# Softmax denominators turned in PSUM, and new hand-written orders for all five queues of an attention-and-FFN kernel

## The chip, the cores and the metric

The kernel runs on the 8 cores of one Trainium2 chip. Each core takes two of the 16 batch entries and reads its own copy of the weights; the cores exchange nothing. The metric is the device time in microseconds of the slowest core. Five engines of a core work from queues of their own, in fixed order: PE (TensorE, matmuls), DVE (VectorE), ACT (ScalarE), POOL (GpSimd) and SP (SyncE, which issues the transfers here). They wait for each other with semaphores.

## The reference

A gated cross-attention block and a gated feed-forward block with one of eight small LoRA experts per row, both with residuals, in float32. Cut to what matters:

```python
def _xattn(x, context, mask, Wq, Wkv, Wo, bo):        # H = 16 heads of 64
    q, (k, v) = heads(x @ Wq), heads(split(context @ Wkv))
    sim = einsum('bhid,bhjd->bhij', q, k) * 64 ** -0.5
    sim = clip(where(mask, sim, -big), -5.0, 5.0)
    out = einsum('bhij,bhjd->bhid', softmax(sim), v)
    return merge_heads(out) @ Wo + bo
def _ffn(x, ...):                                     # 8 experts, rank 4
    top1 = argmax(softmax(x @ gate_W.T + gate_b))
    base = x @ wi_W.T + wi_b
    out = sum over i of (top1 == i) * (relu(base + x @ lora_A[i].T @ lora_B[i].T) @ wo_W.T + wo_b)
    return out
x = x + tanh(g_xattn) * _xattn(layernorm(x), ctx, mask, ...)
x = x + tanh(g_ffn) * _ffn(layernorm(x), ...)
```

x and the context are 16 x 256 x 256, the inner width is 1024, the FFN width 1024.

## The kernel before, in words

Every matrix product is done in three matmul passes on parts of the operands: each float32 operand is split into a rounded `hi` part and a remainder `lo`, and hi*hi, hi*lo and lo*hi are summed in PSUM. ACT writes `hi` (line 512, one helper for all), DVE (line 792) or POOL subtracts to get `lo`. The weights come in pieces (4 of `wq` and `wk`, 2 of `wv`, `wo`, `wi`, `wf` and `lora`, one of `gate`); each piece is loaded by SP, split once, and used for both batch entries.

Per batch entry: `x` is normalised (statistics and scaling on DVE, the power -0.5 on POOL), turned by PE (`xT`), and projected. `q` and `k` have four groups (two head pairs each), `v` four pieces. There are eight head pairs: for pair p, `scores p` (line 640) writes the scores of both heads to `s_ps[p % 2]`; `clip p` (DVE, line 902) clips and masks them into `exp_s`; `probs p` on ACT (lines 527, 528) takes the exponential twice, once rounded, once exact; `probs p` on POOL (line 488) makes the remainder; `apply p` (line 660) multiplies with `v`. Beside each head's 64 value columns stand 64 columns of ones, so the bank `o_ps[p % 2]` holds, for the first head, values in partitions 0 to 63 and denominators in 64 to 127, and for the second head the other way round.

Normalisation of a pair, before: `den p` on ACT copies the two denominator halves to `o_raw` in the partitions where the values lie (lines 534, 535). `norm p` on DVE (lines 822 to 830) transposes that in blocks of 32, takes the reciprocal of one column per block, transposes the reciprocals back over 32 columns each, and multiplies the two halves of values. `o` on ACT and POOL then splits two pairs at a time, and `wo` (line 721) projects. The second normalisation, the gate, the choice of the expert (`choose`, DVE), `up`, `add_lora` and `y` (line 783) follow.

What sets the order of the work is five lists written out in the file, one for each queue (`TENSOR_ORDER` to `SYNC_ORDER`). An entry such as `norm 1.3` names a step, the batch entry and the number within it. The code of a queue goes through its list and issues each step's waits and instructions. `fill` in PE's list is two matmuls on the identity into `o_ps[1]` that nobody reads; eleven more of them stand at the start. `hi:` and `lo:` steps split a piece of a weight. The two general PSUM banks `g_ps` are given in turn, in the order of PE's list; a step that takes a bank waits until the step before it on that bank has been read.

Of the kernel before, what the change touches and what calls it, by code (L numbers as in the profile page):

```python
# [24 lines left out]

SCALAR_ORDER = (
# [9 lines left out]

VECTOR_ORDER = (
# [10 lines left out]

GPSIMD_ORDER = (
# [5 lines left out]

SYNC_ORDER = (
# [3 lines left out]


def in_order(text):

# [8 lines left out]
def gated_cross_attention_and_lora_ffn(nc, x, ctxT, small, Wq, Wk, Wv, Wo, gateA, wiT, woT, lora_rows, out):  # L72
# [30 lines left out]
    with ExitStack() as ctx:  # L103
# [249 lines left out]
        def piece_of(src, i):  # L353

            return src[i:i + 1, :, :].rearrange("a p n -> p (a n)")
# [682 lines left out]
```

## Time and profile before

| | |
|---|---|
| time, median of 3 runs | 136.86 us (136.79 to 136.93) |
| profiled execution | 137.7 us, slowest span 135.9 us (core 2), spans of the others 134.3 to 135.0 |
| busy, core 2 | PE 125.9 us (93%), PEld 117.3, DVE 99.9 (73%), ACT 84.7 (62%), POOL 76.1 (56%) |
| instructions, core 2 | PE 1014, DVE 210, ACT 135, POOL 64 |
| chain that ended last | PE 68%, POOL 9%, DMA 6%, ACT 5% |
| transfers | 9.39 MB, nearly all SP's queue |

The busy shares are means over the whole span, and a matmul's end is modelled, so a PE that is shown busy may still have small gaps. PEld is PE's loading of weights, which overlaps the matmuls. "Granted clock" is the share of TensorE's full 2.4 GHz that was granted; the lower level, 1.2 GHz, shows as 0.5. Times within the span count from the first instruction of that core.

### The profile page before, as it was taken

How to read it: one execution, taken by the hardware profiler on the slowest of the kernel's cores; microseconds unless marked ns; L12 is line 12 of the kernel's file. 1: busy time of each engine (PE TensorE's matmuls, PEld its weight loads, DVE VectorE, ACT ScalarE, POOL GpSimd, SP SyncE). 2: the span in 40 equal slices, each digit the busy share in tenths (PEclk: the TensorE clock that was granted, in tenths of full speed). 3: DMA queues.
4: the chain of work that ended last, by engine and by line, in shares of the span. 5: the costliest groups of instructions: out<-in, count | busy, mean ns of one | idle time of the engine just before them, and what ended most of it. 6: DMA issues, size and time to landing. Idle time of an engine off the chain costs nothing.

```text
span 135.9 us, 2685 instructions; the slowest of 8 cores (134.3 to 135.9 us)
## 1 busy us (share of the span) xinstructions
PE 125.9 (93%) x1014; PEld 117.3 (86%) x1014; DVE 99.9 (73%) x210; ACT 84.7 (62%) x135; POOL 76.1 (56%) x64
## 2 busy tenths in 40 slices
PE   5994999999999999999999999698969998989992
PEld 5993988888899999989999998498959998979991
DVE  0362689886899999989799999987999468251711
ACT  3117574959978999998966975759893410111500
POOL 3233573666399677899949885976992303200000
PEclk9999689999999999999999999999999999999999
DMA  3889993334900000000005300000000000110011
GB/s 116 180 244 303 323 319 153 93 139 19 341 33 0 2 5 0 0 0 5 0 14 220 78 4 0 0 0 0 7 0 0 0 5 0 39 39 0 5 39 39
DMA packets 4332, 9.39 MB, mean 69 GB/s; under 512 B 608, under 2 KB 1120, under 8 KB 4320
## 3 DMA queue, kind: packets, MB, share of 16 engines
q1 hardware_dynamic: 4320, 9.22, 22.4%
q8 instruction: 8, 0.13, 0.4%
q14 instruction: 4, 0.03, 0.1%
HBM read 8.70 MB, written 0.52 MB: 68 GB/s over the span
## 4 chain that ended last, share of the span: by engine, by line
PE 68%; POOL 9%; DMA 6%; ACT 5%; issue 4%; DVE 4%; SPq 1%; DVEq 0%; POOLq 0%
PE o_ps L660 14%; PE g_ps L692 8%; PE s_ps L640 8%; PE g_ps L706 7%; PE g_ps L677 7%; PE g_ps L783 6%; DMA w_buf<-in_Wv 6%; PE s_ps L721 5%; PE s_ps L763 4%; PE g_ps L721 4%; POOL probs_lo_part L488 4%; PE g_ps L763 2%; POOL oT_lo L469 2%; POOL wi_lo L463 2%; ACT v_hi L512 1%
## 5 line engine op out<-in xcount | busy, mean ns | idle before, releaser
L488 POOL TENSOR_TENSOR probs_lo_part<-exp_s,probs_hi_part 128x1024 fp32r<-128x1024 f32 (+1 forms) x16 | 37.7, 2361 | 12.1 <-ACT exp_s L528 12.1
L902 DVE SCALAR_TENSOR_TENSOR exp_s<-s_ps,bound 128x1024 f32<-128x1024 f32 x16 | 19.4, 1221 | 1.5 <-PE s_ps L640 1.3
L527 ACT ACTIVATE probs_hi_part<-exp_s 128x1024 fp32r<-128x1024 f32 x16 | 16.9, 1056 | 2.5 <-DVE exp_s L902 2.4
L528 ACT ACTIVATE exp_s<-exp_s 128x1024 f32<-128x1024 f32 x16 | 16.8, 1047 | 0.0
L469 POOL TENSOR_TENSOR oT_lo<-o_raw,oT_hi 128x512 fp32r<-128x512 f32 x8 | 10.4, 1304 | 6.3 <-ACT oT_hi L512 6.3
L660 PE MATMUL o_ps<-probs_lo_part,v_hi 128*128 128x256 f32 x64 | 10.5, 287 | 1.2 <-POOL probs_lo_part L488 1.1
L660 PE MATMUL o_ps<-probs_hi_part,v_hi 128*128 128x256 f32 x64 | 10.7, 290 | 0.0
L660 PEld LDWEIGHTS o_ps<-probs_lo_part,v_hi 128*128 128x128 f32 x64 | 8.8, 191 | 1.7 <-POOL probs_lo_part L488 1.5
L660 PE MATMUL o_ps<-probs_hi_part,v_lo 128*128 128x256 f32 x64 | 10.2, 282 | 0.0
L660 PEld LDWEIGHTS o_ps<-probs_hi_part,v_hi 128*128 128x128 f32 x64 | 8.7, 189 | 0.8
L660 PEld LDWEIGHTS o_ps<-probs_hi_part,v_lo 128*128 128x128 f32 x64 | 8.8, 190 | 0.0
L640 PE MATMUL s_ps<-qT_hi,kT_hi 64*128 64x256 f32 x64 | 8.1, 321 | 0.0
L783 PE MATMUL g_ps<-wf_hi,inter_hi 128*128 128x256 f32 x32 | 7.9, 285 | 0.0
L456 POOL TENSOR_TENSOR rstd<-var_eps,neg_half 128x2 f32<-128x2 f32 x4 | 2.8, 697 | 9.0 <-DVE var_eps L805 8.8
L783 PE MATMUL g_ps<-wf_lo,inter_hi 128*128 128x256 f32 x32 | 7.8, 283 | 0.0
L534 ACT ACTIVATE o_raw<-o_ps 64x256 f32<-64x256 f32 x16 | 6.1, 381 | 2.8 <-PE o_ps L660 1.4
L792 DVE TENSOR_TENSOR kT_lo<-g_ps,kT_hi 128x512 fp32r<-128x512 f32 x8 | 6.1, 767 | 2.1 <-ACT kT_hi L512 2.1
L822 DVE STREAM_TRANSPOSE den_T<-o_raw 128x256 f32<-128x256 f32 x16 | 7.0, 438 | 0.9 <-ACT o_raw L535 0.7
L826 DVE STREAM_TRANSPOSE o_raw<-den_inv 128x256 f32<-128x256 f32 x16 | 7.1, 446 | 0.6
L512 ACT ACTIVATE qT_hi<-g_ps 128x512 fp32r<-128x512 f32 x8 | 4.8, 596 | 3.9 <-PE g_ps L677 3.6
L677 PE MATMUL g_ps<-xT_hi,wq_hi 128*128 128x256 f32 x32 | 5.4, 289 | 1.8 <-DVE xT_lo L792 1.8
L829 DVE TENSOR_TENSOR o_raw<-o_ps,o_raw 64x256 f32<-64x256 f32 x16 | 6.7, 417 | 0.5
(176 smaller groups left out, 359.8 us busy)
## 6 DMA issues: line engine op xcount, KB each, us to landing
w_buf<-in_Wk SPq DMA_DIRECT2D x4, 256.0 KB, 8.6
w_buf<-in_Wv SPq DMA_DIRECT2D x2, 512.0 KB, 9.2
w_buf<-in_Wq SPq DMA_DIRECT2D x4, 256.0 KB, 9.0
w_buf<-in_Wo SPq DMA_DIRECT2D x2, 512.0 KB, 9.3
w_buf<-in_woT SPq DMA_DIRECT2D x2, 512.0 KB, 5.7
w_buf<-in_wiT SPq DMA_DIRECT2D x2, 512.0 KB, 4.2
x_in<-in_x SPq DMA_DIRECT2D x3, 256.0 KB, 3.4
c_in<-in_ctxT SPq DMA_DIRECT2D x2, 256.0 KB, 4.0
```

Of the source, the lines that this page charges most:

```text
L469: pool.tensor_tensor(oT[1][:, 2 * k:2 * k + 2, :], o_raw[:, s:s + 2, :], as_f32(oT[0][:, 2 * k:2 * k + 2, :]), ALU.subtract).then_inc(o_lo, 1)
L488: pool.tensor_tensor(lo, exp_s[:, k % 2, heads, :, :], as_f32(hi), ALU.subtract) \
L527: act.activation(probs[0][:, k % 2, :, :, :], c, ACT.Exp, scale=SCALE).then_inc(exp_hi, 1)
L528: act.activation(c, c, ACT.Exp, scale=SCALE).then_inc(exp_done, 1)
L640: last = pe.matmul(s_ps[a][:, h, j, :], kT[kp][rows, slot, a, keys], qT[qp][rows, slot, a, :], start=j == 0 and n == 0, stop=j == JC - 1 a ...
L660: last = pe.matmul(o_ps[k % 2][:, h, :], v[vp][:, j, k, h:h + 2, :].rearrange("k a d -> k (a d)"), probs[pp][:, k % 2, h, j, :], start=n = ...
L677: last = pe.matmul(ps[:, T * a:T * a + T], wq[wp][:, c, cols], xT[xp][:, c, :], start=n == a == c == 0, stop=n == 2 and a == 1 and c == KC ...
L692: last = pe.matmul(ps[:, M * a:M * a + M], wk[wp][:, c, cols], cT[xp][:, c, :], start=n == a == c == 0, stop=n == 2 and a == 1 and c == KC ...
L706: last = pe.matmul(ps[:, :], cT[xp][:, c, 128 * j:128 * j + 128], wv[wp][:, c, HALF * half:HALF * half + HALF], start=n == c == 0, stop=n ...
L721: last = pe.matmul(ps[:, 0:D], oT[op][:, c, 128 * k:128 * k + 128], wo[wp][:, c, :], start=n == c == wp == 0, stop=n == 1 and c == NP - 1)
L783: last = pe.matmul(ps[:, 0:D], inter[ip][:, f, 128 * k:128 * k + 128], wf[wp][:, f, :], start=n == f == wp == 0, stop=n == 1 and f == FC - 1)
L902: last = dve.scalar_tensor_tensor(exp_s[:, k % 2, :, :, :].rearrange("p h j t -> p (h j) t"), s_ps[k % 2][:, :, :, :].rearrange("p h j t - ...
```

## The change

Three things are changed. The denominators are no longer copied by ACT: DVE transposes the whole PSUM bank (both heads, values and denominators) into `den_T`, now twice as wide, takes the reciprocals of each head's denominators in the partitions where they come out (64 to 127 for the first head, 0 to 63 for the second), spreads them into a new tile `inv`, and multiplies the values with `inv` read from the other half of the partitions. The `den` steps of ACT's list and their semaphore go; the wait for `o_lo`, which frees the slot of `o_raw`, goes from `den` to `norm`. All five lists are written anew. Three pieces of work move between DVE and POOL: the last `probs` remainder of the second entry, of which DVE made half, `lo:wf 0.1` and one piece of `wq` go to POOL, while the first piece of `wk` goes to POOL and the second to DVE. PE has three `fill` steps in place of six.

```diff
 VECTOR_ORDER = (
-    "choose 0.0, clip 1.6, norm 1.4, clip 1.7, norm 1.5, probs 1.7, up 0.0, up 0.1, norm 1.6, norm 1.7, "
-    "lo:wf 0.1, x2 1.0, x2_stats 1.0, up 0.2, x2 1.1, x2_stats 1.1, up 0.3, x2_norm 1.0, y 0.0, x2T 1.0, y 0.1, "
+    "choose 0.0, clip 1.6, norm 1.4, clip 1.7, up 0.0, norm 1.5, up 0.1, norm 1.6, norm 1.7, up 0.2, x2 1.0, "
+    "up 0.3, x2_stats 1.0, x2 1.1, x2_stats 1.1, x2_norm 1.0, y 0.0, x2T 1.0, y 0.1, choose 1.0, up 1.0, up 1.1, "
...
-        den_T = sb("den_T", [128, T])
+        den_T = sb("den_T", [128, 2, T])
         den_inv = sb("den_inv", [128, T // 32])
+        inv = sb("inv", [128, T])
...
-                elif what == "den":
-
-                    wait(act, pv_mm, b, k)
-                    wait(act, o_lo, b, k // 2 - 2)
-                    slot = k % 4
-                    act.activation(o_raw[0:64, slot, :], o_ps[k % 2][64:128, 0, :], ACT.Copy)
-                    act.activation(o_raw[64:128, slot, :], o_ps[k % 2][0:64, 1, :], ACT.Copy) \
-                        .then_inc(den_copied, 1)
...
                 slot = p % 4
-                wait(dve, den_copied, b, p)
+                wait(dve, pv_mm, b, p)
+                wait(dve, o_lo, b, p // 2 - 2)
...
-                dve.transpose(den_T[:, :], o_raw[:, slot, :]).then_inc(den_turned, 1)
+                dve.transpose(den_T[:, :, :].rearrange("p h t -> p (h t)"),
+                              o_ps[p % 2][:, :, :].rearrange("p h t -> p (h t)")).then_inc(den_turned, 1)
                 wait(dve, den_turned, b, p)
-                dve.reciprocal(den_inv[:, :], den_T[:, 0:T:32]).then_inc(inverted, 1)
+                dve.reciprocal(den_inv[64:128, :], den_T[64:128, 0, 0:T:32])
+                dve.reciprocal(den_inv[0:64, :], den_T[0:64, 1, 0:T:32]).then_inc(inverted, 1)
                 wait(dve, inverted, b, p)
-                dve.transpose(o_raw[:, slot, :].rearrange("p (a b) -> p a b", b=32),
+                dve.transpose(inv[:, :].rearrange("p (a b) -> p a b", b=32),
                               den_inv[:, :, None].to_broadcast([128, T // 32, 32])).then_inc(inv_spread, 1)
                 wait(dve, inv_spread, b, p)
-                dve.tensor_tensor(o_raw[0:64, slot, :], o_ps[p % 2][0:64, 0, :], o_raw[0:64, slot, :], ALU.mult)
-                dve.tensor_tensor(o_raw[64:128, slot, :], o_ps[p % 2][64:128, 1, :], o_raw[64:128, slot, :],
+                dve.tensor_tensor(o_raw[0:64, slot, :], o_ps[p % 2][0:64, 0, :], inv[64:128, :], ALU.mult)
+                dve.tensor_tensor(o_raw[64:128, slot, :], o_ps[p % 2][64:128, 1, :], inv[0:64, :],
                                   ALU.mult).then_inc(o_normed, 1)
```

One normalisation in DVE's queue, before:

```order
L822 STREAM_TRANSPOSE den_T<-o_raw 128x256
L824 RECIPROCAL den_inv<-den_T 128x8
L826 STREAM_TRANSPOSE o_raw<-den_inv 128x256
L829 TENSOR_TENSOR o_raw<-o_ps,o_raw 64x256
L830 TENSOR_TENSOR o_raw<-o_ps,o_raw 64x256
```

The same in the changed kernel:

```order
L815 STREAM_TRANSPOSE den_T<-o_ps 128x512
L818 RECIPROCAL den_inv<-den_T 64x8
L819 RECIPROCAL den_inv<-den_T 64x8
L821 STREAM_TRANSPOSE inv<-den_inv 128x256
L824 TENSOR_TENSOR o_raw<-o_ps,inv 64x256
L825 TENSOR_TENSOR o_raw<-o_ps,inv 64x256
```

Five instructions became six; the first is twice as long and reads PSUM. The head of DVE's queue, from behind the normalised `x` to the first clip (`exp_s`), before:

```order
L792 TENSOR_TENSOR wk_lo<-w_buf,wk_hi 128x2x256
L792 TENSOR_TENSOR xT_lo<-g_ps,xT_hi 128x512
L792 TENSOR_TENSOR wv_lo<-w_buf,wv_hi 128x2x512
L792 TENSOR_TENSOR kT_lo<-g_ps,kT_hi 128x512
L792 TENSOR_TENSOR qT_lo<-g_ps,qT_hi 128x512
L792 TENSOR_TENSOR wv_lo<-w_buf,wv_hi 128x2x512
L792 TENSOR_TENSOR v_lo<-g_ps,v_hi 128x4x2x64
L792 TENSOR_TENSOR wq_lo<-w_buf,wq_hi 128x2x256
L893 TENSOR_SCALAR bound<-rows_in 128x2x2 x2
L792 TENSOR_TENSOR kT_lo<-g_ps,kT_hi 128x512
L902 SCALAR_TENSOR_TENSOR exp_s<-s_ps,bound 128x1024
```

The same stretch of the changed kernel's queue:

```order
L783 TENSOR_TENSOR kT_lo<-g_ps,kT_hi 128x512
L783 TENSOR_TENSOR wk_lo<-w_buf,wk_hi 128x2x256
L783 TENSOR_TENSOR xT_lo<-g_ps,xT_hi 128x512
L783 TENSOR_TENSOR wq_lo<-w_buf,wq_hi 128x2x256
L783 TENSOR_TENSOR kT_lo<-g_ps,kT_hi 128x512
L783 TENSOR_TENSOR wv_lo<-w_buf,wv_hi 128x2x512
L783 TENSOR_TENSOR qT_lo<-g_ps,qT_hi 128x512
L783 TENSOR_TENSOR wq_lo<-w_buf,wq_hi 128x2x256
L888 TENSOR_SCALAR bound<-rows_in 128x2x2 x2
L783 TENSOR_TENSOR v_lo<-g_ps,v_hi 128x4x2x64
L897 SCALAR_TENSOR_TENSOR exp_s<-s_ps,bound 128x1024
```

Two splits of `k`, two of `wq` and the bounds now stand ahead of the first `v_lo`, and the second `wv_lo` has gone behind the clip. POOL's queue late in the second batch entry, from the first remainder behind `wi_lo`, before:

```order
L488 TENSOR_TENSOR probs_lo_part<-exp_s,probs_hi_part 128x1024
L469 TENSOR_TENSOR oT_lo<-o_raw,oT_hi 128x512
L488 TENSOR_TENSOR probs_lo_part<-exp_s,probs_hi_part 128x1024
L469 TENSOR_TENSOR oT_lo<-o_raw,oT_hi 128x512
L495 TENSOR_TENSOR x_in<-x_in,rows_in 128x512
L488 TENSOR_TENSOR probs_lo_part<-exp_s,probs_hi_part 128x1024
L488 TENSOR_TENSOR probs_lo_part<-exp_s,probs_hi_part 128x512
L469 TENSOR_TENSOR oT_lo<-o_raw,oT_hi 128x512 x2
```

The same in the changed kernel:

```order
L487 TENSOR_TENSOR probs_lo_part<-exp_s,probs_hi_part 128x1024 x3
L468 TENSOR_TENSOR oT_lo<-o_raw,oT_hi 128x512
L487 TENSOR_TENSOR probs_lo_part<-exp_s,probs_hi_part 128x1024
L462 TENSOR_TENSOR wf_lo<-w_buf,wf_hi 128x1024
L468 TENSOR_TENSOR oT_lo<-o_raw,oT_hi 128x512 x2
L494 TENSOR_TENSOR x_in<-x_in,rows_in 128x512
```

Three remainders now stand together, the last is whole, the second half of `wf` follows it, and the residual (`x_in`) comes after the last `oT_lo`.

## Rows read from the trace of the kernel before

**Rows 1.** The page, first part: busy us, share of the span, instructions.

```profile
PE 125.9 (93%) x1014; PEld 117.3 (86%) x1014; DVE 99.9 (73%) x210; ACT 84.7 (62%) x135; POOL 76.1 (56%) x64
```

**Rows 2.** Spans and mean granted clock of two cores.

```profile
core 0: 134.9 us, clock 1.000
...
core 2: 135.9 us, clock 0.987
```

**Rows 3.** A stretch of core 0: length; busy PE, PEld, DVE, ACT, POOL; clock, DMA.

```profile
40.00:80.00 40.00, 40.00 (x344) 37.93 (x346) 37.58 (x74) 35.42 (x55) 33.19 (x17) 1.00 0.11 28
```

**Rows 4.** A stretch of core 0, DVE alone: length, busy (instructions).

```profile
17.14:105.03 87.89, 79.99 (x164) 1.00 0.18 54
```

**Rows 5.** DVE's waits there: us in total, times, longest.

```profile
DVE kT_lo L792 <- ACT kT_hi L512: 2.5, 4, 0.9
DVE exp_s L902 <- PE s_ps L640: 1.3, 2, 1.2
DVE den_T L822 <- ACT o_raw L535: 0.8, 2, 0.7
DVE v_lo L792 <- ACT v_hi L512: 0.3, 1, 0.3
```

**Rows 6.** Core 0, DVE in time, one normalisation: start us, duration us, what.

```profile
76.79 0.43 DVE L822 STREAM_TRANSPOSE den_T<-o_raw 128x256 f32<-128x256 f32 x1
77.26 0.20 DVE L824 RECIPROCAL den_inv<-den_T 128x8 f32<-128x8 f32 x1
77.50 0.45 DVE L826 STREAM_TRANSPOSE o_raw<-den_inv 128x256 f32<-128x256 f32 x1
77.97 0.42 DVE L829 TENSOR_TENSOR o_raw<-o_ps,o_raw 64x256 f32<-64x256 f32 x1
78.40 0.43 DVE L830 TENSOR_TENSOR o_raw<-o_ps,o_raw 64x256 f32<-64x256 f32 x1
78.86 0.48 DVE L950 SCALAR_TENSOR_TENSOR x<-g_ps,tgate,x 128x256 f32<-128x256 f32 x1
```

**Rows 7.** Core 0, DVE groups by line: busy us, mean ns, idle before.

```profile
L829 DVE TENSOR_TENSOR o_raw<-o_ps,o_raw 64x256 f32<-64x256 f32 x16 | 6.7, 416 | 0.5
...
L792 DVE TENSOR_TENSOR qT_lo<-g_ps,qT_hi 128x512 fp32r<-128x512 f32 x7 | 4.8, 680 | 0.0
```

**Rows 8.** Core 0, DVE in time, instructions that move, and two casts.

```profile
17.74 1.18 DVE L792 TENSOR_TENSOR wq_lo<-w_buf,wq_hi 128x512 fp32r<-128x512 f32 x1
...
20.34 1.22 DVE L902 SCALAR_TENSOR_TENSOR exp_s<-s_ps,bound 128x1024 f32<-128x1024 f32 x1
...
22.08 1.74 DVE L792 TENSOR_TENSOR wk_lo<-w_buf,wk_hi 128x512 fp32r<-128x512 f32 x1
...
90.84 0.20 DVE L862 CAST down_s<-x2n 128x64 fp32r<-128x64 f32 x1
90.95 0.19 DVE L863 CAST down_s<-x2n 128x64 fp32r<-128x64 f32 x1
...
98.60 0.80 DVE L792 TENSOR_TENSOR probs_lo_part<-exp_s,probs_hi_part 128x512 fp32r<-128x512 f32 x1
```

**Rows 9.** Core 0, ACT groups by line: the denominator copies, first half.

```profile
L534 ACT ACTIVATE o_raw<-o_ps 64x256 f32<-64x256 f32 x16 | 6.1, 382 | 2.8 <-PE o_ps L660 1.4 <-POOL oT_lo L469 1.0
```

**Rows 10.** Core 0, ACT in time: splits that wait for transfers.

```profile
6.93 0.63 ACT L512 ACTIVATE wk_hi<-w_buf 128x512 fp32r<-128x512 f32 x1 [2.79 <-DMA w_buf<-in_Wk]
9.87 1.06 ACT L512 ACTIVATE wv_hi<-w_buf 128x1024 fp32r<-128x1024 f32 x1 [2.31 <-DMA w_buf<-in_Wv]
```

**Rows 11.** A stretch of core 0, all engines; the last number is GB/s.

```profile
10.00:17.00 7.00, 4.81 (x33) 4.14 (x32) 4.21 (x5) 5.62 (x10) 3.62 (x3) 1.00 0.95 298
```

**Rows 12.** Core 0, the chain that ended last: start us, us, what.

```profile
104.47 3.29 PE s_ps L721 x24
107.76 0.24 PE g_ps L771 x2
108.00 2.89 PE s_ps L721 x24
```

**Rows 13.** Core 0, PE's waits: us in total, times, longest.

```profile
PE g_ps L742 <- ACT c_in L512: 0.6, 1, 0.6
```

More of the change, by code:

```diff
@@ L225, in gated_cross_attention_and_lora_ffn @@
         exp_done = event("exp_done", NP)
-        den_copied = event("den_copied", NP)
         o_hi = event("o_hi", NG)
@@ L347, in wait_bank @@
                 wait(pe, FREES[before[-1][0]], *before[-1][1:])
-        gate_buf = den_T[:, 0:KC * GA].rearrange("p (k n) -> p k n", k=KC)
+        gate_buf = den_T[:, 0, 0:KC * GA].rearrange("p (k n) -> p k n", k=KC)
         lora_buf = [t[:, :, :].rearrange("p i d -> p (i d)") for t in (x2[0], x2n[0])]
@@ L378, in gated_cross_attention_and_lora_ffn @@
             "wo": [chunks_piece(wo, Wo, i, w_buf[6 + i]) for i in range(2)],
-            "gate": [(piece_of(gateA, 0), den_T[:, 0:KC * GA], gate_buf, [part[:, :, :] for part in gate_w])],
+            "gate": [(piece_of(gateA, 0), den_T[:, 0, 0:KC * GA], gate_buf, [part[:, :, :] for part in gate_w])],
             "wi": [columns_piece(wi, wiT, i, w_buf[i][:, :]) for i in range(2)],
```

67 rows, old and new, of tables (GPSIMD_ORDER, SCALAR_ORDER, SYNC_ORDER, TENSOR_ORDER) are left out of this document.

## The prediction

> **What bounds the kernel now.** I read the page's first part, the spans of the cores, then one undisturbed core by stretches, its waits, and its instructions in order of time. The page seems to say that TensorE is the bound: PE is busy 93% of the span, VectorE (DVE) only 73% [rows 1]. That share is a mean over stages. Core 2, which the page shows, ran part of its second stretch at the lower of the two clock levels (0.987 mean granted) and took 135.9 us; core 0 kept the upper one and took 134.9 us [rows 2]. I therefore work on core 0. Between 40 and 80 us all of PE's 40.00 us are busy, and DVE has 37.58, ACT 35.42, POOL 33.19 [rows 3]. From the first `v_lo` of DVE (17.14 us) to the end of the last normalisation (105.03 us) DVE is busy 79.99 of 87.89 us [rows 4]. Of the 7.9 us between, the waits listed for DVE's instructions in this stretch make 4.9, with a few tenths for `xT` 5.1 [rows 5]; the rest, 2.8 us, are gaps of a few hundredths inside chains of dependent instructions, as in the five instructions of one normalisation, which follow each other at once [rows 6]. So over 88 us DVE has 5.1 us in which it could do more. PE and DVE are both the bound, and a change that adds work to DVE has no cover for it.
>
> **The change part by part.**
>
> *Normalisation on DVE.* There are 16, all inside the stretch. One takes 2.07 us from its first transpose to the instruction behind it [rows 6]. After the change the first transpose reads both heads of the PSUM bank, 512 elements per partition in place of 256. The slope per element is read from two DVE forms: 128x512 takes 680 ns, 64x256 takes 416 [rows 7], so 264/256 = 1.03 ns, and 256 more elements cost 0.26 us. The trace has no transpose out of PSUM. Its bounds are 0.1 us less (a PSUM source cheaper by a quarter than the SBUF source of 0.43) and 0.5 more (the length doubles the whole 0.43); I take 0.26, as the 680 ns row itself reads PSUM. The Trainium skill, "VectorE: DVE Perf Modes", section on the TRN2 errata, gives PSUM sources a larger fixed cost than SBUF sources (120 against 58 cycles at 0.96 GHz): by it the estimate is 65 ns more for each transpose, 16 x 65 ns = 1.0 us over all. The only sign here is against it, since the PSUM-fed 680 ns row is no slower than the SBUF-fed 128x512 forms, but those have two inputs.
>
> The reciprocal becomes two, of 64 partitions each, over the same 8 elements. The second costs between 0.11 us, the spacing of two casts on the same partitions, which overlap [rows 8], and 0.20, the whole duration [rows 6]. The two multiplications of one normalisation work on lower and upper halves as the two reciprocals will, and they don't overlap at all: 0.42 long, 0.43 apart [rows 6]. I take 0.21. The skill's rule speaks against the change here too (same page, section on two Vector instructions with no wait between them): an instruction whose start partition lies in another quadrant than its predecessor's is held until all earlier ones finished. The trace's multiplications agree; no run so far shows it for reciprocals. The multiplications keep shape and count, with one operand from the other half of the partitions: nothing in the trace prices that, bounds 0 and 0.1 each, I take 0. Sum: 16 x (0.26 + 0.21) = +7.6 us on DVE.
>
> *Copies on ACT.* Both copies of each of the 16 pairs go: 32 x 0.38 = 12.2 us [rows 9]. ACT is not the bound, so this is worth only what DVE waited for ACT: 2.5 (`kT_lo`), 0.8 (`den_T`), 0.3 (`v_lo`) and the few tenths of `xT_lo` [rows 5]. With a seventh of its work gone ACT should answer sooner. I keep 1.0 of those 3.8, and the 1.3 for `s_ps`, which is PE's. The new order adds a place: ACT does both exponentials of the first pair ahead of the second `q`, so DVE meets that `q` late; for it I put 0.5. Waits become 2.8, a gain of 2.3 us; the bounds are 0.8 (all for ACT and more gone) and 5.1 (none gone).
>
> *Work moved off DVE or ahead of the stretch.* From the new queue of DVE: the second `wq_lo`, the bounds and the second `kT_lo` now stand before the first `v_lo`; before, they took from 17.74 to 20.34, 2.6 us of the stretch [rows 8]. The half of the last `probs` (0.80) goes to POOL whole, and one more `wq_lo` goes there, about 0.7. The `wk_lo` of 1.74 us, which ran beside POOL's split of the same form, should take the 0.68 of its shape: 1.1. A `wv_lo` moves into the stretch: 128x1024, 1.2 by the clip of that shape [rows 7, 8]. Net -2.6 - 0.8 - 0.7 - 1.1 + 1.2 = -4.0 us. Bounds: -2.9 if `wk_lo` keeps its 1.74, and -4.5 if a split more is lighter. The second half of `wf_lo` also goes to POOL, 2.4 us behind its last `probs`; it stood after the stretch on DVE, and hides on POOL behind the last two normalisations, each over 2 us; uncovered it would cost those 2.4.
>
> *The head.* What sets the start of the stretch is when weights land. ACT's split of the third transfer of 256 KB could start at 6.93 and that of the next 512 KB at 9.87 [rows 10]; from 10 us on the transfers run at 298 GB/s [rows 11], that is 512 KB in 1.76 us. In SP's new queue `wv` comes after seven quarters of a megabyte, so it lands near 9.87 + 1.76 = 11.6. Behind it in queue order: `wv_hi` 1.06, `kT_hi` 0.59, then DVE's `kT_lo` 0.6, `wv_lo` 1.2, `qT_lo` 0.6, `wq_lo` 0.6, the bounds 0.3: about 16.5 in place of 17.14, -0.6 us. Bounds: 15.5 (the landing of 9.87 kept) and 17.6 (the bounds collide with POOL). TensorE's earlier `k` and the shorter run of filling matmuls win nothing beyond this, as DVE, not PE, is late. The projections, whose operands DVE splits, wait there as before.
>
> *Middle and tail.* PE's pairs of scores now stand together in more places; PE has slack then, so 0. After the last normalisation: the first `wo` of the second batch took 3.29 us against 2.89 of the second, with 0.24 of `add_lora` between [rows 12]; the new order has `add_lora` ahead of both, while DVE still normalises, and one wait for the last `oT` stays. That is 0.6. The wait of 0.6 us for `gateT` [rows 13] is filled by `up 1.0`: 0.5. Together -1.1, bounds 0 and -1.4.
>
> *Sum.* +7.6 - 2.3 - 4.0 - 0.6 - 1.1 = -0.4 us: 134.9 becomes 134.5 on an undisturbed core. The profiled execution took 137.7 for a slowest span of 135.9, 1.8 around it; core 0 with the same 1.8 makes 136.7, 0.2 under the median of 136.86. So 136.86 - 0.4 = 136.5 us, with +/-1.0 for this case alone (135.5 to 137.5).
>
> **The rivals.** *A: DVE's waits nearly vanish.* For it speaks that 3.8 of the 5.1 us end with ACT [rows 5]; against, that a queue in fixed order meets new late places. With 0.8 left in place of 2.8, and the head at its lower bound (-1.0), 136.5 - 3.0 = 133.5; with half of that, 135.0, which I take for it. *B, on the other side: the waits stay, with another name.* Place: DVE's new first transpose, which waits for PE's `apply` itself and, from the fifth pair on, for POOL's `oT_lo`. In the old order a copy on ACT took up that wait; now DVE stands, and the clips and splits queued behind it with it, and PE, ACT and POOL wait for those. Price: waits of 5.1 and not 2.8, 136.5 + 2.3 = 138.8. It decides the sign once more than 3.2 us of waits remain. For it: all three engines are above 33 of 40 us busy [rows 3]. *C: the transpose out of PSUM has the larger fixed cost.* 1.0 us more: 137.5. The errata section named above is its ground. *D: the chip doesn't see the change*, as PE is the bound of 40 to 80 and only the tail is won: -1.1, 135.8; its time lies in my own range, and DVE's rows speak against it.
>
> **How the numbers follow.** Forecast 0.45 (D in it), A 0.22, B 0.23, C 0.10. A measurement of this kernel tells 0.2%, 0.27 us, from no change: 136.59 to 137.13 is "same". Of the forecast's 0.45 I put 0.27 below, 0.16 inside, 0.02 above. Faster 0.27 + 0.22 = 0.49, same 0.16, slower 0.02 + 0.23 + 0.10 = 0.35. The range reaches half-way into A and up to B: 134.6 to 138.8; the forecast's own is 135.5 to 137.5.
>
> **What would show it.** Right: the transpose of 128x512 near 0.70 us, normalisations 2.5 us apart, DVE from its first `v_lo` to the last normalisation still without more than 3 us of waits, starting near 16.5, that end near 105.4, gate without a wait. Wrong: a transpose of 1 us or more (then 137.5 and up); long waits of DVE for `o_ps` (B); PE with no wait on DVE between 30 and 80 us (A or D); a lower clock on several cores in the head, where the fills were.

## The result and the profile after

The changed kernel takes 140.48 us, median of 4 runs (139.80 to 141.63). The kernel before, run beside it on the same chip, takes 136.9 (136.79 to 138.18). The ratio is 1.025, 95% interval 1.016 to 1.034: slower, though whether by more than 2% is not decided. Here and below, runs that cores at a lower clock made clearly longer than the kernel's others are left out of medians and ratios. The forecast was 136.5 with a range of 134.6 to 138.8, so the time lies 1.7 us above the upper end.

The profiled execution took 139.8 us. Its eight cores took 137.2 to 138.0, all at the upper clock level, so core 0 stands against core 0 of before: 138.0 against 134.9 [rows 2], 3.1 us more where 0.4 less was forecast. The page of the changed kernel, first part, and by engine the chain that ended last:

```profile
PE 123.6 (90%) x1002; PEld 113.7 (82%) x1002; DVE 103.7 (75%) x224; ACT 73.0 (53%) x103; POOL 78.5 (57%) x65
...
DVE 42%; PE 33%; issue 10%; ACT 4%; DMA 4%; POOL 3%; SPq 1%; DVEq 0%; ACTq 0%
```

ACT lost the 12 us of copies and DVE gained 4 us [rows 1]. The chain tells more than the shares: before, 68% of it was PE; now DVE has the largest part, 42%. The stretch from the first `v_lo` to the end of the last normalisation, core 0, DVE alone (length, busy), and DVE's waits in it (total, times, longest), which answer to [rows 4] and [rows 5]:

```profile
16.61:108.56 91.95, 84.97 (x174) 1.00 0.20 53
```

```profile
DVE qT_lo L783 <- ACT qT_hi L511: 1.6, 3, 0.7
DVE v_lo L783 <- ACT v_hi L511: 1.4, 2, 0.7
DVE kT_lo L783 <- ACT kT_hi L511: 0.5, 1, 0.5
DVE exp_s L897 <- PE o_ps L651: 0.5, 2, 0.3
```

The stretch starts 0.5 us earlier and ends 3.5 us later. (The other cores agree: on those at the upper clock it begins at 16.45 to 17.27 us before and at 15.93 to 16.66 after, and its length is 87.9 and 91.9 us on each of them.) DVE is busy 5.0 us more (84.97 against 79.99) and idle 0.9 us less (6.98 against 7.90). Of the wait for ACT's copies nothing is left, but DVE now waits for ACT's `qT_hi` and `v_hi`. One normalisation in time (start us, duration us), which answers to [rows 6]:

```profile
45.17 0.71 DVE L815 STREAM_TRANSPOSE den_T<-o_ps 128x512 f32<-128x512 f32 x1
45.91 0.20 DVE L818 RECIPROCAL den_inv<-den_T 64x8 f32<-64x8 f32 x1
46.12 0.20 DVE L819 RECIPROCAL den_inv<-den_T 64x8 f32<-64x8 f32 x1
46.35 0.45 DVE L821 STREAM_TRANSPOSE inv<-den_inv 128x256 f32<-128x256 f32 x1
46.83 0.42 DVE L824 TENSOR_TENSOR o_raw<-o_ps,inv 64x256 f32<-64x256 f32 x1
47.26 0.43 DVE L825 TENSOR_TENSOR o_raw<-o_ps,inv 64x256 f32<-64x256 f32 x1
47.72 0.72 DVE L815 STREAM_TRANSPOSE den_T<-o_ps 128x512 f32<-128x512 f32 x1
```

47.72 - 45.17 = 2.55 us, against 2.07. What else DVE pays shows in two places where POOL works beside it. DVE and POOL of the changed kernel, core 0, first in the head, then at the second layer normalisation:

```profile
23.83 1.50 DVE L783 TENSOR_TENSOR wk_lo<-w_buf,wk_hi 128x512 fp32r<-128x512 f32 x1
...
83.78 1.45 DVE L801 TENSOR_SCALAR x2n<-x,moments,rstd 128x256 f32<-128x256 f32 x2
```

```profile
23.48 1.30 POOL L462 TENSOR_TENSOR wk_lo<-w_buf,wk_hi 128x512 fp32r<-128x512 f32 x1
24.74 1.75 POOL L462 TENSOR_TENSOR wq_lo<-w_buf,wq_hi 128x512 fp32r<-128x512 f32 x1
...
83.46 1.30 POOL L468 TENSOR_TENSOR oT_lo<-o_raw,oT_hi 128x512 fp32r<-128x512 f32 x1
```

`wk_lo` still takes 1.50 us, not the 0.68 of its shape, and `x2n` takes 1.45 since `o 1.0` moved ahead of `x2_bias` in POOL's list, so that POOL's `oT_lo` now runs beside it.

Behind the stretch, what PE and DVE wait for first, and DVE's later wait for the gate (what ended the wait stands in brackets):

```profile
109.33 0.39 PE L712 MATMUL s_ps<-wo_hi,oT_hi 128*128 128x256 f32 x1 [0.90 <-ACT oT_hi L511]
```

```profile
111.89 0.48 DVE L945 SCALAR_TENSOR_TENSOR x_in<-s_ps,tgate,x_in 128x256 f32<-128x256 f32 x1 [2.61 <-POOL x_in L494]
...
123.66 0.17 DVE L832 TENSOR_TENSOR logits<-g_ps,rows_in 128x16 f32<-128x16 f32 x1 [2.19 <-PE g_ps L733]
```

From the last normalisation to the end of the span it takes 138.00 - 108.56 = 29.44 us, against 134.90 - 105.03 = 29.87.

### The profile page after: what moved, and what is told of

It reads as the page before. It is cut to its first block, busy times and chain, and to the rows that moved or that the text cites. A ratio compares the mean times of both kernels' runs of the same rounds, so it can differ in the third digit from the quotient of the medians.

```text
span 138.0 us, 2643 instructions; the slowest of 8 cores (137.2 to 138.0 us)
## 1 busy us (share of the span) xinstructions
PE 123.6 (90%) x1002; PEld 113.7 (82%) x1002; DVE 103.7 (75%) x224; ACT 73.0 (53%) x103; POOL 78.5 (57%) x65
## 4 chain that ended last, share of the span: by engine, by line
DVE 42%; PE 33%; issue 10%; ACT 4%; DMA 4%; POOL 3%; SPq 1%; DVEq 0%; ACTq 0%
DVE den_T L815 7%; DVE exp_s L897 7%; PE g_ps L774 6%; PE g_ps L668 6%; DVE inv L821 5%; DVE o_raw L825 5%; PE g_ps L697 5%; PE s_ps L754 4%; DMA x_in<-in_x 4%; PE s_ps L712 4%; PE o_ps L651 3%; DVE den_inv L819 2%; PE g_ps L683 2%; DVE den_inv L818 2%; DVE v_lo L783 2%
## 5 line engine op out<-in xcount | busy, mean ns | idle before, releaser
L487 POOL TENSOR_TENSOR probs_lo_part<-exp_s,probs_hi_part 128x1024 fp32r<-128x1024 f32 x16 | 38.4, 2406 | 17.1 <-ACT exp_s L527 17.1
L815 DVE STREAM_TRANSPOSE den_T<-o_ps 128x512 f32<-128x512 f32 x16 | 11.3, 708 | 0.1
L511 ACT ACTIVATE oT_hi<-o_raw 128x512 fp32r<-128x512 f32 x8 | 5.0, 628 | 10.3 <-DVE o_raw L825 10.3
L787 DVE BATCH_NORM_STATS2 stats<-x_in 128x6 f32<-128x256 f32 x6 | 2.4, 419 | 7.5 <-DMA x_in<-in_x 7.5
L821 DVE STREAM_TRANSPOSE inv<-den_inv 128x256 f32<-128x256 f32 x16 | 7.1, 446 | 0.5
L631 PEld LDWEIGHTS s_ps<-qT_hi,kT_hi 64*128 64x128 f32 x64 | 5.1, 185 | 2.9 <-issue 2.0
L462 POOL TENSOR_TENSOR wq_lo<-w_buf,wq_hi 128x512 fp32r<-128x512 f32 x2 | 3.0, 1523 | 7.6 <-ACT wq_hi L511 7.6
```

What stands on the lines that cost most here:

```text
L487: pool.tensor_tensor(lo, exp_s[:, k % 2, heads, :, :], as_f32(hi), ALU.subtract) \
L631: last = pe.matmul(s_ps[a][:, h, j, :], kT[kp][rows, slot, a, keys], qT[qp][rows, slot, a, :], start=j == 0 and n == 0, stop=j == JC - 1 a ...
L815: dve.transpose(den_T[:, :, :].rearrange("p h t -> p (h t)"), o_ps[p % 2][:, :, :].rearrange("p h t -> p (h t)")).then_inc(den_turned, 1)
L821: dve.transpose(inv[:, :].rearrange("p (a b) -> p a b", b=32), den_inv[:, :, None].to_broadcast([128, T // 32, 32])).then_inc(inv_spread, 1)
```

## The experiments

The theory: DVE alone is the bound of the changed kernel for 90 us, and what the new normalisation adds to it is paid one for one. The rival: the new orders cost the time, by late places they brought. Spans below are those of core 0 where nothing else is said.

**Orders alone.** The changed kernel's five lists with the old normalisation; in ACT's list the copy steps stand again:

```diff
-    "probs 0.1, k 0.2, v 0.3, hi:wo 0.0, hi:wo 0.1, probs 0.2, k 0.3, q 0.3, ctx 1.0, probs 0.3, xT 1.0, "
+    "probs 0.1, k 0.2, v 0.3, hi:wo 0.0, hi:wo 0.1, probs 0.2, k 0.3, den 0.0, q 0.3, den 0.1, ctx 1.0, probs "
```

> The new orders of all five queues with the old normalisation: ACT copies the denominators again (32 copies of 0.38 us, put behind the apply they belong to), DVE turns 128x256 out of SBUF. Theory 1 (VectorE alone is the bound of the changed kernel, and what the new normalisation added is paid one for one): the normalisation's pitch goes back from 2.55 to 2.07, 16 x 0.48 = 7.7 us less on DVE, of which waits for ACT's copies and TensorE's own work take back about half; core 0 from 138.0 to about 134 to 135, time 136 to 137, no slower than before. Rival (the new orders are what costs: new late places such as x2_norm beside POOL's oT_lo, the residual behind wf_lo): the loss stays without the new normalisation, time 139 or more.

Measured: 138.44 us, ratio 1.010 (1.005 to 1.015); core 0 took 135.5, core 3 at a clock of 0.988 took 137.0. The stretch of DVE and its waits:

```profile
16.30:106.17 89.87, 77.53 (x158) 1.00 0.19 54
```

```profile
DVE qT_lo L792 <- ACT qT_hi L512: 2.8, 4, 1.0
DVE v_lo L792 <- ACT v_hi L512: 2.1, 3, 0.7
DVE den_T L822 <- ACT o_raw L535: 1.8, 2, 1.6
```

Neither expectation fits whole. By core the orders alone cost 0.6 us. They take 2.5 us of work from DVE (79.99 to 77.53), and give back more: DVE is idle 12.3 us in place of 7.9, mostly for ACT, which still copies (where the copies stand was chosen by hand here).

**The normalisation alone.** The old lists, with the `den` steps taken out, and the new normalisation; a line of ACT's list:

```diff
-    "k 0.2, probs 0.1, tanh 0.0, hi:wo 0.0, v 0.3, hi:wo 0.1, probs 0.2, k 0.3, ctx 1.0, den 0.0, den 0.1, "
+    "0.2, probs 0.1, tanh 0.0, hi:wo 0.0, v 0.3, hi:wo 0.1, probs 0.2, k 0.3, ctx 1.0, q 0.3, xT 1.0, probs "
```

> The old orders of all queues (ACT's copy steps taken out) with the new normalisation. Theory 1: +7.7 us on DVE, less what DVE waited for ACT (3.8 us listed before, of which perhaps 2 to 3 goes): core 0 from 134.9 to 139.5 to 140.5, time 141 to 142.5, slower than the changed kernel, since the new orders take 2.4 us of work out of the stretch. Rival (the orders are what costs): the new normalisation alone stays near before, 137 to 138.

Measured: 145.24 us, ratio 1.060 (1.057 to 1.064). Core 2, at the upper clock throughout, took 141.4; its stretch:

```profile
16.69:111.52 94.83, 88.81 (x180) 1.00 0.19 50
```

DVE has 8.8 us more work than before, 1.4 more than the normalisations' 7.4 (1.1 of it in one scaling, shown in the last section), and 1.9 us less idle. Removing ACT's copies is worth some 1.9 in the old lists, a rough figure, as DVE's work differs. In the new ones it is worth more: at nearly the same work of DVE it stands idle 12.34 us with the copies and 7.64 without (the first kernel of the next experiment), so 4.7. So the lists belong to the new normalisation and make it 3.4 us cheaper (141.4, on that core, to 138.0). They don't make it cheap enough.

**The added cost taken away.** The first kernel leaves out the second head's half of the turn and one reciprocal, the second kernel only the reciprocal:

```diff
-                dve.transpose(den_T[:, :, :].rearrange("p h t -> p (h t)"),
-                              o_ps[p % 2][:, :, :].rearrange("p h t -> p (h t)")).then_inc(den_turned, 1)
+                dve.transpose(den_T[:, 0, :], o_ps[p % 2][:, 0, :]).then_inc(den_turned, 1)
...
-                dve.reciprocal(den_inv[64:128, :], den_T[64:128, 0, 0:T:32])
-                dve.reciprocal(den_inv[0:64, :], den_T[0:64, 1, 0:T:32]).then_inc(inverted, 1)
+                dve.reciprocal(den_inv[:, :], den_T[:, 0, 0:T:32]).then_inc(inverted, 1)
```

> The changed kernel with its cost on DVE taken back and nothing else: the first transpose reads only the first head's 256 columns of the PSUM bank and one reciprocal covers all 128 partitions, so the second head is scaled by wrong numbers. ACT still has no copies. Theory 1: DVE 7.7 us lighter, core 0 from 138.0 down to TensorE's own pace, 133 to 134, time 135 to 136. Rival (the orders or waits are what costs): falls by less than 2 us, time 138.5 or more.

> The changed kernel with one reciprocal of 128 partitions in place of two of 64 (the second head gets wrong inverses); the transpose of 512 columns stays. DVE is 16 x 0.21 = 3.4 us lighter. Theory 1, paid one for one: core 0 from 138.0 to 134.6 to 135.2, time about 137. Were DVE only partly the bound, about half of it: 138.8. Rival (orders cost): within 0.5 us of the changed kernel's 140.5.

Measured: 133.69 us, ratio 0.974 (0.968 to 0.981), core 0 130.4; and 138.40 us, ratio 1.010 (1.004 to 1.016), core 0 134.5. The stretch of the one and of the other kernel:

```profile
15.86:100.77 84.91, 77.27 (x158) 1.00 0.21 60
```

```profile
16.33:105.18 88.85, 81.88 (x158) 1.00 0.15 54
```

| core 0 | work taken from DVE | stretch | change | span | change |
|---|---|---|---|---|---|
| changed kernel | | 91.95 | | 138.0 | |
| one reciprocal less (16 x 0.21) | 3.4 | 88.85 | -3.1 | 134.5 | -3.5 |
| reciprocal and half the turn less (16 x 0.48) | 7.7 | 84.91 | -7.0 | 130.4 | -7.6 |

In both steps nine tenths of the work taken away come off the stretch: the theory holds nearly whole, and the rival falls as the main cause. The spans shrink by a little more, but part of that is chance: the stretch starts at 16.61, 16.33 and 15.86 us in these three traces, and nothing ahead of it was edited. By time the second kernel gains 2.1 us on the changed one, nearer to the half that its expectation names for a DVE that is only partly the bound; but in each of its runs that count, the slowest core had a clock of 0.987 or 0.988, so the stretch decides. The first kernel also shows that PE had slack left at 134.9: with the same matmuls, but for three `fill` steps, core 0 gets to 130.4. In its page, which shows its slowest core, the chain is PE's again:

```profile
PE 67%; DVE 13%; POOL 5%; DMA 4%; issue 4%; ACT 4%; SPq 1%; DVEq 0%; ACTq 0%
```

**What a turn and a reciprocal cost.** In odd pairs the turn reads SBUF, and both reciprocals work on partitions 64 to 127:

```diff
+                    dve.transpose(den_T2[:, :], den_T[:, :, :].rearrange("p h t -> p (h t)")).then_inc(den_turned, 1)
...
+                    dve.reciprocal(den_inv[64:128, :], den_T2[64:128, 0:T:32])
+                    dve.reciprocal(den_inv2[64:128, :], den_T2[64:128, T:2 * T:32]).then_inc(inverted, 1)
```

> The changed kernel with the odd pairs' normalisation altered: its transpose of 128x512 reads a buffer in SBUF in place of the PSUM bank, and both its reciprocals work on the same partitions 64 to 127 (the odd pairs' results are wrong). If PSUM sources carried the larger fixed cost, odd transposes would take some 0.06 us less than the even ones; if only the length counts, both about 0.71. If an instruction whose start partition lies elsewhere is held, the odd reciprocals start about 0.1 us apart and the even ones 0.21; if not, both 0.21.

Core 0 took 137.0. DVE's groups (busy us, mean ns), even pairs first, and an odd pair's reciprocals in time:

```profile
L818 DVE STREAM_TRANSPOSE den_T<-o_ps 128x512 f32<-128x512 f32 x8 | 5.7, 706 | 0.0
L821 DVE STREAM_TRANSPOSE den_T<-den_T 128x512 f32<-128x512 f32 x8 | 5.6, 705 | 0.1
```

```profile
38.21 0.20 DVE L827 RECIPROCAL den_inv<-den_T 64x8 f32<-64x8 f32 x1
38.33 0.16 DVE L828 RECIPROCAL den_inv<-den_T 64x8 f32<-64x8 f32 x1
```

706 and 705 ns: a turn out of PSUM costs what one out of SBUF costs, so rival C has no ground. By the Trainium skill, "VectorE: DVE Perf Modes", section on the TRN2 errata, the two would differ by 62 cycles (120 against 58); for this instruction they don't. The reciprocals start 0.12 us apart on the same partitions, and 0.21 apart on different ones (45.91 and 46.12 above). This agrees with the same page's section on two Vector instructions with no wait between them.

**Two turns in place of one long one,** so that one reciprocal does:

```diff
+                dve.transpose(den_T[64:128, 0, :], o_ps[p % 2][64:128, 0, :])
+                dve.transpose(den_T[0:64, 0, :], o_ps[p % 2][0:64, 1, :]).then_inc(den_turned, 1)
...
+                dve.reciprocal(den_inv[:, :], den_T[:, 0, 0:T:32]).then_inc(inverted, 1)
```

> The changed kernel with the turn of 128x512 replaced by two of 64x256 that write one buffer, so that one reciprocal of 128 partitions does. If a 64x256 transpose out of PSUM takes as long as a 64x256 multiplication (0.42, 0.43 apart), a normalisation takes 0.86 + 0.24 + the rest against 0.75 + 0.44 + the rest: 0.06 to 0.1 us less, 1.0 to 1.6 us over 16; core 0 136.5 to 137. If it takes 0.44 or more with a gap, no gain: 138.

Measured: 141.78 us, ratio 1.037 (1.030 to 1.043), core 0 138.4. One normalisation, up to its second transpose:

```profile
37.04 0.45 DVE L815 STREAM_TRANSPOSE den_T<-o_ps 64x256 f32<-64x256 f32 x1
37.50 0.44 DVE L816 STREAM_TRANSPOSE den_T<-o_ps 64x256 f32<-64x256 f32 x1
37.98 0.20 DVE L818 RECIPROCAL den_inv<-den_T 128x8 f32<-128x8 f32 x1
38.22 0.45 DVE L820 STREAM_TRANSPOSE inv<-den_inv 128x256 f32<-128x256 f32 x1
```

38.22 - 37.04 = 1.18 us, and 46.35 - 45.17 = 1.18 in the changed kernel. The reciprocal saved pays for the second start, no more.

**POOL's two places.** `o 1.0` goes behind `x2_bias` again, `residual 1.0` ahead of `lo:wf 0.1`:

```diff
-    "x2_rstd 0.0, o 1.0, x2_bias 0.0, lo:wi 0.1, probs 1.4, probs 1.5, probs 1.6, o 1.1, probs 1.7, lo:wf 0.1, "
-    "o 1.2, o 1.3, residual 1.0, x2_rstd 1.0, x2_bias 1.0")
+    "0.0, x2_bias 0.0, o 1.0, lo:wi 0.1, probs 1.4, probs 1.5, probs 1.6, o 1.1, probs 1.7, residual 1.0, "
+    "lo:wf 0.1, o 1.2, o 1.3, x2_rstd 1.0, x2_bias 1.0")
```

> The changed kernel with two steps of POOL moved: the third o of the first batch's second half goes behind x2_bias again, so that x2_norm on DVE runs without a POOL instruction beside it, and the second residual goes ahead of the last split of wf. Theory: x2_norm takes 0.73 in place of 1.45 and DVE's stretch gets 0.7 us shorter; the wait of 2.6 us for the residual goes but gives nothing back, since TensorE's wo was later anyway. Core 0 from 138.0 to 137.3. Rival (the residual's wait is on the path): 135 to 136. Rival (the order of o matters to wo): 138 or more.

Measured: 140.15 us, ratio 1.023 (1.017 to 1.030), core 0 137.0. DVE at the two places:

```profile
83.60 0.73 DVE L801 TENSOR_SCALAR x2n<-x,moments,rstd 128x256 f32<-128x256 f32 x2
...
110.41 0.48 DVE L945 SCALAR_TENSOR_TENSOR x_in<-s_ps,tgate,x_in 128x256 f32<-128x256 f32 x1 [2.04 <-PE s_ps L712]
```

`x2n` is back to 0.73, so it was POOL's `oT_lo` that doubled it; DVE's stretch (16.48 to 107.65) is 0.8 us shorter. The wait for POOL's residual is gone, and DVE stands for PE's `wo` instead; from the last normalisation to the end it is 29.35 us in place of 29.44. That 2.61 us wait was not on the path. By time the gain can't be told from none.

**The inverses by ACT.** ACT has 47% of the span free. If it makes the inverse as exp(-ln(d)), DVE keeps only the two multiplications:

```diff
+                    act.activation(inv[64:128, k % 2, :], o_ps[k % 2][64:128, 0, :], ACT.Ln)
+                    act.activation(inv[0:64, k % 2, :], o_ps[k % 2][0:64, 1, :], ACT.Ln).then_inc(ln_done, 1)
+                    wait(act, ln_done, b, k)
+                    act.activation(inv[:, k % 2, :], inv[:, k % 2, :], ACT.Exp, scale=-1.0).then_inc(inv_ready, 1)
```

> The new orders, and the inverses taken from DVE altogether: ACT computes ln of both heads' denominators out of PSUM (two of 64x256) and exp of minus that (128x256), about 1.2 us a pair; DVE keeps the two multiplications, 0.86 us of 2.55. Theory 1 (DVE alone is the bound): DVE 27 us lighter, ACT 19 heavier; the time falls until another engine sets it, core below 132, time 132 to 134. Rival (ACT's queue in fixed order becomes the bound, or its function tables must be switched at each pair): 138 and up, with ACT busy or idle behind table switches. The first orders-only run, where ACT's copies cost 4.7 us against the same orders without them, speaks for the rival in part.

Measured: 176.35 us, ratio 1.288 (1.280 to 1.296). The page's costliest groups hold the reason:

```profile
L530 ACT ACT_TABLE_LOAD x16 | 20.5, 1283 | 0.3
L533 ACT ACT_TABLE_LOAD x16 | 20.5, 1283 | 0.3
```

32 loads of a function table, 41 us of ACT, in front of every ln and of every exp behind it. The Trainium skill, "ScalarE: Activation LUTs", section "Table sets: the hidden batching unit", says that one set holds both functions; what was placed here by itself did not choose it. With that set loaded by hand:

```diff
+            table(0)
...
                     act.activation(tgate[:, :], gates[:, :], ACT.Tanh).then_inc(tanh_done, 1)
+                    table(6)
```

> As the run with ln and exp on ACT, but the function tables are loaded by hand, twice in all: one set with exp and tanh at the start, one with ln and exp behind the single tanh, which moves ahead of the third pair's exponentials. The 32 loads of 1.28 us (41 us of ACT) of that run go. Theory (DVE's work is what the changed kernel pays, and ACT has room for 19 us): core 0 130 to 133, time 132 to 135. Rival (a chain pair by pair through ACT's fixed queue, 1.2 us on ACT and then 0.86 on DVE behind whatever stands before it, is longer than the chain on DVE alone): 137 to 142, with DVE waiting on ACT's inverses.

Measured: 139.9 us, ratio 1.021 (1.016 to 1.027), core 0 135.9. The 41 us are gone, and DVE is busy only 59% of the span, but it waits (core 0):

```profile
DVE exp_s L897 <- PE o_ps L663: 5.3, 6, 1.8
DVE kT_lo L795 <- ACT kT_hi L511: 4.7, 5, 2.3
DVE o_raw L824 <- ACT inv L539: 4.5, 5, 2.8
```

Two of these waits end with ACT; the first ends with PE, whose `apply` stood 2.3 us for POOL's remainders. In the chain of the page ACT has 30%, after 4% in the changed kernel. This is the rival's mechanism, though what each wait costs was not tried by itself. So the load was shared, with ln for the odd pairs only (`LN` in the first kernel); the second kernel uses ACT's copies and the old normalisation for the odd pairs instead (`CP`):

```diff
+                if p in LN:
+                    wait(dve, inv_ready, b, LN.index(p))
...
+                if p in CP:
+                    wait(dve, den_copied, b, CP.index(p))
+                    dve.transpose(den_T[:, 0, :], o_raw[:, slot, :]).then_inc(den_turned, 1)
```

> Ln and exp on ACT for every odd pair only, the changed kernel's normalisation on DVE for every even one; one table of each kind loaded by hand, as in the run for all pairs. DVE 8 x 1.7 = 13.6 us lighter, ACT 9.6 heavier. Theory (DVE's work is what is paid, until another engine sets the end): below the run with all pairs if ACT is the bound there, core 0 130 to 132, time 132 to 134. Rival (waits for ACT's odd inverses hold DVE's queue and the even pairs behind them): 136 to 139.

> The new orders; odd pairs with ACT's copies and the old normalisation of 2.07, even pairs with the new one of 2.55. Between the changed kernel (core 138.0) and the orders-only run (135.2 to 135.5). If both costs are spread evenly over the pairs: 136.7. If ACT's copies cost only where ACT is crowded, and half of them find room: 134 to 135, time no slower than before.

Measured: ln for odd pairs 136.90 us, ratio 0.996 (0.992 to 1.001), core 0 133.0, no difference from before that can be told; copies for odd pairs 139.06, ratio 1.017 (1.010 to 1.024), core 0 136.5, between the two kernels that it mixes (138.0 and 135.5), as if both costs were spread evenly over the pairs.

Last, ln for odd pairs with POOL's two places (their diff stands above) and, in ACT's list, the last ln ahead of the third `up`:

```diff
-    "1.5, probs 1.7, up 0.1, up 0.2, den 1.7, o 1.2, up 0.3, o 1.3, x2T 1.0, gateT 1.0, downT 1.0, up 1.0, up "
+    "1.5, probs 1.7, up 0.1, den 1.7, up 0.2, o 1.2, up 0.3, o 1.3, x2T 1.0, gateT 1.0, downT 1.0, up 1.0, up "
```

> The kernel with ln and exp on ACT for odd pairs (core 0 at 133.0), with POOL's two steps at the places that made x2_norm 0.73 us (1.0 us of span in that run), and ACT's last ln ahead of its third up, as DVE waited 1.75 us for that inverse while ACT stood for TensorE. Theory: both are on the path, 0.5 to 1.0 and 0.4 to 0.9 us; core 0 131.3 to 132.2, time 135 to 136, faster than before by 0.7 to 1.4%. Rival (with DVE relieved TensorE sets the end, as its waits in that run were few): core 132.6 to 133, time 136.5 to 137, no difference from before.

Measured: 135.14 us beside 137.31 of before in the same session, ratio 0.985 (0.977 to 0.993): faster than before, where the changed kernel was slower, though whether by more than 2% is not decided. Core 0 took 132.6, against 134.9. The two edits did what they were made for, but little of it is left at the end: the stretch is 86.6 us on every core, against 87.5 in the run without them, and the part behind it grew from 29.55 to 30.13 on core 0: DVE's waits there, of which POOL's residual ended 2.8 us and PE's `wo` 0.9, now end with `wo` alone, 3.8 us in all. That is the rival's core time, and the spans of the eight cores overlap (132.5 to 133.3, against 132.6 to 133.8). By time the two kernels differ in the clock: the four runs counted here had no core below 0.997, while in six of the nine without the edits a core at 0.985 to 0.987 was the slowest. So that this kernel counts as faster and the other as no different is not shown to be the work of the two edits.

## Why the prediction was wrong

| step, core 0, us | forecast | measured |
|---|---|---|
| normalisation on DVE | +7.6 | +7.7 (16 x 0.48) |
| work moved off DVE | -4.0 | -2.4 |
| DVE's waits | -2.3 | -1.2 |
| head | -0.6 | -0.5 |
| tail | -1.1 | -0.4 |
| sum | -0.4 | +3.2 (span: +3.1) |

The measured column: DVE's busy time grew by 4.98 in the stretch; its turns and reciprocals account for +7.4 of that, so the moved work is -2.4. The 16 x 0.02 us of gaps that the sixth instruction brings make +7.4 into +7.7, and the idle time's -0.9 into -1.2.

- **The cost was right.** 0.71 for the turn (0.69 forecast), 0.20 + 0.21 for the reciprocals, nothing for the operand from the other half of the partitions. A price for a form that the trace did not hold came out of a slope between two forms that it did hold.
- **The work moved off DVE was mis-sized.** The step that said that `wk_lo` "should take the 0.68 of its shape" failed: beside POOL's splits it took 1.50, so 0.24 was saved and not 1.1. And the step did not ask what `o 1.0` ahead of `x2_bias` puts beside `x2_norm`: 0.72 us more, shown by moving it back. The two make the 1.6 us that the term fell short by, and put it outside its own bounds (-2.9 to -4.5). The rest came as forecast; the piece of `wq` that DVE took from POOL in exchange stands ahead of the stretch.
- **The waits were mis-sized.** The term kept 2.8 us, and the trace lists 4.0: the late `q` took 1.6 where 0.5 was allowed, and a late `v`, which had no term of its own, took 1.4. The orders-only run shows why this term could not be read off DVE's waits: in the new lists the copies cost 4.7 us of idle time, in the old ones some 1.9. What a wait is worth belongs to a list, not to a step.
- **The tail was mis-sized.** Of the 0.6 for `wo 1.0` only the 0.24 of `add_lora` [rows 12] can have come, as PE still waited 0.90 for the last `oT`. Of the 0.5 at the gate little is left: with `up 1.0` ahead of it DVE's wait for the gate grew from 1.4 to 2.2 us, and the choice of the expert, counted from the last normalisation, began 0.6 us later (15.1 against 14.5).
- **Three of the four gains fell short together.** The moved work and the tail were put near the better ends of their bounds, the waits in the middle, and the misses (1.6, 0.7, 1.1) make 3.4 of the 3.5 us between forecast and trace. The head came as forecast, on every core at the upper clock. The stated range reaches up to rival B, one miss alone, and had no room for three.
- **The reading that PE is co-bound went too far** [rows 3]. PE busy for 40 of 40 us did not mean that it had no slack: the kernel with the cost taken away does the same matmuls, but for the fills, in 4.5 us less than before. That DVE alone bound the kernel before is not shown, as no run took work from DVE in the old lists.
- **Rivals.** B gave the sign, and its condition, more than 3.2 us of waits, came true, but at `qT_lo` and `v_lo`: at the place that it named, its first transposes, DVE stood 0.1 us in all. A and D are excluded by the span, C by the 706 and 705 ns.

The remaining 0.7 us between 139.8 and the median of 140.48 are not in the chain told here: in two of the other three runs single cores at a mean clock of 0.985 to 0.988 were the slowest, with 138.9 and 139.8; in the third it was a core of 138.4 at the upper clock. What takes the clock there was not tried.

## What to carry to other kernels

Where an engine is busy for 80 of 88 us, price what is added to it as paid nearly in full, and give every promised gain on it the worse end of its bounds until a row shows better. Before moving SBUF work on POOL, look at what DVE does at that moment. A wait's worth belongs to one order of the queue: test a change of code and a change of order apart, and try half of a move, as sharing the inverses between ACT and DVE beat giving them all to either.

## What the chip showed that was not expected

- SBUF-to-SBUF work of DVE beside POOL took twice its time: `x2n` 1.45 against 0.73 us, and a `wk_lo` 1.50 against 0.68; POOL's own split grew too, 1.75 against 1.30. The Trainium skill, "SBUF — State Buffer", section "Who interferes with whom", has VectorE and GpSimd share a pair of ports, and agrees with these. A clip, which reads PSUM, kept its 1.22 us beside POOL's remainder (at 22.10). One and the same instruction shows both times: in the kernel before, core 0's `wk_lo` began 0.09 us behind a split of POOL and took 1.74 us; core 2's, nearly over when POOL's split began, took 0.68.
- In the kernel with the new normalisation alone, a scaling of 128x256 that takes 0.35 us elsewhere took 1.43 on core 2, where POOL's `oT_lo` had begun 0.02 us ahead of it:

```profile
44.49 1.30 POOL L468 TENSOR_TENSOR oT_lo<-o_raw,oT_hi 128x512 fp32r<-128x512 f32 x1 [0.88 <-ACT oT_hi L511]
```

```profile
44.51 1.44 DVE L881 TENSOR_SCALAR rows_in<-rows_in,tgate 128x256 f32<-128x256 f32 x1
```

- A change of function table cost ACT 1.28 us each time, and two functions used in turns brought one at each use: 32 loads, where two were enough.
